# One attention projection less in the expert stage: value and output weights multiplied on the chip

## The chip, the core and the metric

The kernel runs on one NeuronCore of a Trainium2 chip. The metric is the device time of one execution in microseconds; the core's own span, from its first to its last instruction, is a little shorter. Engines are named as in the profile: PE is TensorE (matmuls; PEld its weight loads), DVE VectorE, ACT ScalarE, POOL GpSimd, SP SyncE, which issues the DMAs here.

## What is computed

A batch of 16 samples of 256 tokens with 128 features passes four blocks: a retention attention, an expert block, a two-layer transformer and a second expert block, each between a modulated layer norm and a gated residual. The change touches the second one, the expert stage, and puts preparation into the first. Its attention has one head of width 128:

```python
q = x @ Wq + bq
k = x @ Wk + bk
v = x @ Wv + bv
attn = jax.nn.softmax(jnp.einsum('bqh,bkh->bqk', q, k) * scale, axis=-1)
a = jnp.einsum('bqk,bkh->bqh', attn, v) @ Wo + bo
x = x + a
gates = jax.nn.softmax(x @ Wg + bg, axis=-1)
hmid = jax.nn.relu(jnp.einsum('bsh,ehd->bsed', x, W1) + b1)
eout = jnp.einsum('bsed,edh->bseh', hmid, W2) + b2
y = jnp.einsum('bse,bseh->bsh', gates, eout)
return x + y
```

Eight experts of width 512 act on every token. Rows of attn sum to one, so `attn @ (x Wv + bv) Wo + bo` is the same as `attn @ (x (Wv Wo)) + (bv Wo + bo)`.

## The kernel before

The four stages follow each other. Within each, every engine's program is written out by hand step by step, and semaphores tie the engines together; an engine takes its instructions in the order written, so one that waits holds up all behind it. Every stage is a software pipeline: step `i` works on several samples at once, each at another point of its way ("lag").

**Retention stage** (`pe_a`, `act_a`, `dve_a`, `pool_a`; steps 0 to 21). For the sample at lag 4, ACT copies the attention output out of PSUM (L480) and squares it (`sqA`, L483). PE waits for the square and sums it over each head with four matmuls of two columns (L413, into bank 7), after which come the products for the sample at lag 2 (`product`, L260 to L262), the attended values (L392 to L398), the transposes of a norm (L332) and the rest. In steps 7 to 14 ACT also splits the experts' weights (L505). The retention stage's last steps carry early parts of the expert stage.

**Expert stage** (`pe_b`, `act_b`, `dve_b`, `pool_b`, `sp_b`). Samples go in pairs through the experts: a pair's hidden layer has 32 chunks of 128 rows by 512 tokens. Each chunk takes two fp32 products, each in three passes over high and low halves: W1 chunk (L260 to L262 from `xp_hi`, `xp_lo`) and, three slots later, W2 chunk (the same lines, from `hi_b`, `lo_b`). A step `i` has 16 slots `k`, one W1 chunk and one W2 chunk each. Per slot ACT makes two ReLU evictions (`r_b` L916, `hi_b` L917), DVE their difference (`lo_b`, L1042); every fourth slot DVE multiplies an expert's output by its gate (L1035) and POOL adds it up (L1078). Chunks start with step 3; steps 1 and 2, the loop's head, have attention work only, and dummy matmuls (`UNREAD`, L730).

Beside the chunks, written into fixed slots, each step carries the attention of one sample (`atts`, lag 1), and the end of the one before (`outs`, lag 2; the first step of each lag takes samples 0 and 1 together):

- slot 1: q and k projections on PE (L744), ACT evicts them; slot 4: scores (L750), DVE takes the maxima
- slot 5: v projection on PE (L758), DVE copies v; slot 6: Exp on ACT (L876); slot 7: DVE scales P (L982)
- slot 10: PE transposes P (L780), ACT evicts it (L885); slot 13: attended values on PE (L802), ACT adds bv and evicts them as `at_b` (L898)
- in the next step, slot 8: output projection on PE (L774), DVE adds bo and the stage's input to make `xpT` (L987); slot 10: ACT makes `xp_hi` (L892); slot 11: PE's logits (L792), DVE's bias (L1005), `xp_lo` (L1009) and softmax parts; slot 13: Exp of the logits on ACT (L903); slot 14: gates on DVE (L1021 to L1025)
- slot 14: PE transposes the normalised input of a later sample (L332), ACT makes `hT` (or `h2T`) of it (L907)

PE starts a pair's W1 chunks when `xp_lo` of both samples is there (`SB["xl"]`). The two low halves `w1_lo`, `w2_lo` of the experts' weights are made by DVE near the loop's head (L948).

The order that ties the head together is this one, in ACT's slot 13:

```python
for a in atts if k == 13 else ():
    act.wait_ge(SB["av"], SB.n("av", a + 1))
    nc.scalar.activation(at_of[a], v_bank[a][:, 0:T], ...)
for o in outs if k == 13 else ():
    act.wait_ge(SB["lg"], SB.n("lg", o * 3 + 3))
    nc.scalar.activation(lg_b[:, 2, :, :], lg_b[:, 1, :, :], ACT.Exp)
```

## Time and profile before

| | |
|---|---|
| median of 3 runs | 1317.11 us (1313.64 to 1318.54) |
| profiled execution | 1321.44 us |
| its span | 1319.7 us |
| mean granted TensorE clock | 0.956 of 2.4 GHz |
| PE, DVE, ACT, POOL busy | 1198.9, 997.0, 942.3, 501.9 us |
| retention stage, expert loop | to about 190 us, 205 to about 625 us |

The page shows one profiled execution. Its busy times are unions of intervals; a matmul's recorded length overlaps the next one's, so that starts of neighbouring matmuls tell their pace and recorded lengths don't. The granted clock has two levels, 0.50 (1.2 GHz) and 1.00 (2.4 GHz). In a timeline a row shows start, length, engine, line, operation and, in brackets, for how long the engine stood idle ahead of it and what released it. An fp32 matmul is recorded as two pieces (x2), a transpose as one.

### The profile page before, as it was taken

The numbers are of one execution on the slowest core, as the hardware profiler recorded it, in microseconds if no ns is written. First come the engines' busy times: TensorE is split into PE (matmuls) and PEld (weight loads), VectorE is DVE, ScalarE is ACT, GpSimd is POOL, SyncE is SP. The second block draws the span as 40 slices with busy tenths as digits, with TensorE's granted clock in tenths as the row PEclk, the third lists the DMA queues.
The fourth block names the chain that finished last, engine by engine and source line by source line (L and its number), as shares of the span: only waits on it lengthen the run. The fifth ranks groups of instructions, "written<-read, shape, count | busy, mean of one in ns | idle before, by whom it ended". The sixth has DMA issues, their size and how long they took to land.

```text
span 1319.7 us, 25516 instructions
## 1 busy us (share of the span) xinstructions
PE 1198.9 (91%) x7780; PEld 990.0 (75%) x7780; DVE 997.0 (76%) x2940; ACT 942.3 (71%) x2309; POOL 501.9 (38%) x669
## 2 busy tenths in 40 slices
PE   4999878999999999999488999999868998999997
PEld 2899867888888888888357778888666666778886
DVE  4788756767776767667689999999857887577675
ACT  1356336888888888888257889888838988456665
POOL 1355513332332323333544331232255651245555
PEclk7899979999999999999689999999969999889999
DMA  8000003212212222122100000000000000000000
GB/s 293 4 9 10 10 3 143 45 45 42 41 39 43 45 41 44 40 47 53 32 13 14 17 13 1 4 9 8 9 20 18 18 14 1 1 13 19 20 19 26
DMA packets 42615, 42.45 MB, mean 32 GB/s; under 512 B 4320, under 2 KB 41440, under 8 KB 42096
## 3 DMA queue, kind: packets, MB, share of 16 engines
q1 hardware_dynamic: 42480, 40.82, 12.3%
q8 instruction: 64, 1.05, 0.3%
q14 instruction: 71, 0.58, 0.1%
HBM read 38.48 MB, written 2.33 MB: 31 GB/s over the span
## 4 chain that ended last, share of the span: by engine, by line
PE 64%; DVE 12%; issue 12%; POOL 6%; ACT 5%; DMA 1%; POOLq 0%; DVEq 0%; ACTq 0%
PE bank L260 13%; PE bank L261 12%; PE bank L262 12%; PE bank L1255 4%; PE bank L1634 4%; PE bank L1188 2%; POOL w_b L641 2%; DVE w_d L1772 2%; PE bank L1200 2%; PE bank L1211 2%; PE bank L332 2%; PE bank L1265 1%; ACT w_a L1654 1%; DVE st L287 1%; DVE xn L324 1%
## 5 line engine op out<-in xcount | busy, mean ns | idle before, releaser
L1042 DVE TENSOR_TENSOR lo_b<-w_ab,hi_b 128x512 fp32r<-128x512 f32 x256 | 206.2, 808 | 117.1 <-ACT hi_b L917 115.2
L916 ACT ACTIVATE w_ab<-bank,pb 128x512 f32<-128x512 f32 x256 | 176.5, 689 | 48.3 <-PE bank L262 31.0
L1078 POOL TENSOR_TENSOR summed_b<-summed_b,w_b 128x512 f32<-128x512 f32 x56 | 97.4, 1740 | 215.9 <-DVE w_b L1035 215.9
L917 ACT ACTIVATE hi_b<-bank,pb 128x512 fp32r<-128x512 f32 x256 | 174.9, 683 | 0.0
L308 POOL TENSOR_TENSOR ve<-mv,epsilons 128x2 f32<-128x2 f32 x128 | 28.9, 226 | 270.1 <-DVE mv L291 269.8
L260 PE MATMUL bank<-xp_hi,w_hi 128*128 128x512 f32 x256 | 117.6, 459 | 0.0
L1989 POOL TENSOR_TENSOR w_a<-w_a 128x512 f32<-128x512 f32 x64 | 83.0, 1296 | 87.8 <-ACT w_a L1728 87.4
L260 PE MATMUL bank<-hi_b,w_hi 128*128 128x512 f32 x256 | 101.9, 398 | 0.7 <-DVE lo_b L1042 0.7
L261 PE MATMUL bank<-xp_lo,w_hi 128*128 128x512 f32 x256 | 101.6, 397 | 0.0
L262 PE MATMUL bank<-xp_hi,w_lo 128*128 128x512 f32 x256 | 101.3, 396 | 0.0
L261 PE MATMUL bank<-lo_b,w_hi 128*128 128x512 f32 x256 | 100.8, 394 | 0.0
L262 PE MATMUL bank<-hi_b,w_lo 128*128 128x512 f32 x256 | 100.7, 393 | 0.0
L311 POOL TENSOR_TENSOR rs<-ve,nhalf 128x2 f32<-128x2 f32 x128 | 90.7, 708 | 10.0
L1712 ACT ACTIVATE w_a<-bank 128x512 f32<-128x512 f32 x72 | 43.0, 597 | 67.8 <-PE bank L262 66.8
L332 PE MATMUL bank<-pm,xn 128*128 128x128 f32 x256 | 50.6, 290 | 37.8 <-DVE xn L324 31.2
L1634 PEld LDWEIGHTS bank<-pd,w_e 128*128 128x128 f32 x576 | 76.1, 193 | 6.5 <-issue 0.4
L1634 PE MATMUL bank<-pd,w_e 128*128 128x128 f32 x576 | 76.8, 277 | 0.2 <-ACT w_a L1728 0.2
L1293 ACT ACTIVATE w_a<-bank,w_d 128x256 f32<-128x256 f32 x128 | 58.9, 472 | 22.4 <-DVE w_d L1360 21.4
L1921 DVE SCALAR_TENSOR_TENSOR w_e<-w_a,bank 128x512 f32<-128x512 f32 x72 | 49.4, 685 | 32.1 <-ACT w_a L1712 32.1
L1728 ACT ACTIVATE w_a<-bank,w_d 128x128 f32<-128x128 f32 x256 | 72.5, 373 | 0.6 <-PE bank L1634 0.3
L260 PE MATMUL bank<-h_hi,w_hi 128*128 128x512 f32 x144 | 64.7, 449 | 8.6 <-DVE w_e L1930 8.6
L1654 ACT ACTIVATE w_a<-bank,w_d 128x256 f32<-128x256 f32 x128 | 61.1, 502 | 12.9 <-DVE w_d L1772 12.9
(275 smaller groups left out, 3537.4 us busy)
## 6 DMA issues: line engine op xcount, KB each, us to landing
G_b<-gates SPq DMA_DIRECT2D x128, 128.0 KB, 4.0
pw<-in_pw SPq DMA_DIRECT2D x1, 4096.0 KB, 14.1
gate<-modrow SPq DMA_DIRECT2D x64, 64.0 KB, 2.9
modb<-modrow SPq DMA_DIRECT2D x32, 128.0 KB, 2.9
X<-in_x SPq DMA_DIRECT2D x4, 512.0 KB, 10.9
out<-X SPq DMA_DIRECT2D x8, 256.0 KB, 2.9
pd<-in_pd SPq DMA_DIRECT2D x1, 1993.0 KB, 10.1
pa<-in_pa SPq DMA_DIRECT2D x1, 1921.5 KB, 10.3
```

Of the source, the lines that this page charges most:

```text
L260: nc.tensor.matmul(out, w_hi, x_hi, start=start, stop=False)
L261: nc.tensor.matmul(out, w_hi, x_lo, start=False, stop=False)
L262: return nc.tensor.matmul(out, w_lo, x_hi, start=False, stop=stop)
L311: nc.gpsimd.tensor_tensor(out=rs[k][:, p, :], in0=(msq[k] if rms else ve[k])[:, p, :], in1=nhalf[:, 0:NT], op=ALU.pow).then_inc(L["rs"], 1)
L332: ins = nc.tensor.transpose(bank[:, t * 128:(t + 1) * 128], xn[k][:, p, t, :], ident)
L916: nc.scalar.activation(r_b[:, g % 3, :], h_banks[g % 3][:, :], ACT.Relu, bias=bias)
L917: nc.scalar.activation(hi_b[:, c % 4, :], h_banks[g % 3][:, :], ACT.Relu, bias=bias)\
L1042: nc.vector.tensor_tensor(out=lo_b[:, c % 4, :], in0=r_b[:, (m * CHUNKS + c) % 3, :], in1=hi_b[:, c % 4, :].bitcast(fp32), op=ALU.subtract)\
L1078: nc.gpsimd.tensor_tensor(out=summed_b[m % 2], in0=src, in1=gated_b[:, e % 2, :], op=ALU.add).then_inc(SBP["s"], 1)
L1634: ins = nc.tensor.matmul(banks[4 + q][:, t * 128:(t + 1) * 128], hidd[:, q, t * 128:(t + 1) * 128], w2D[:, e, :], start=True, stop=True)
L1654: nc.scalar.activation(Pd[:, h, t, :], banks[h][:, t * T:(t + 1) * T], ACT.Exp, bias=tiny_d[:, 0, b % 2, q:q + 1], accum_out=tiny_d[:, 1, ...
L1989: nc.gpsimd.tensor_tensor(out=summed[:, m % 2, :, :], in0=summed[:, m % 2, :, :], in1=scaled[:, k % 2, :, :], op=ALU.add).then_inc(SF["acc ...
```

## The change

It multiplies Wv by Wo once on the chip, in steps 15 and 16 of the retention stage, into the buffer that `at_b` had (`wvT`, then `wvo`), and bv by Wo plus bo into one column (`bvo`). The v projection then takes `wvo`, and the attended values are already what the output projection gave. The output projection, its eviction `at_b` and their semaphores go. The add that makes `xpT` reads the attended values from PSUM directly, in slot 15 of the sample's own step; `xp_hi` moves to slot 2 and `xp_lo` to slot 3 of the next step. The logits stay in slot 11.

```diff
+        FOLD_STEP = 15
+        wvT, wvo = at_bt[:, 0:128], at_bt[:, 128:256]
+        fold_mm, fold = sem("fold_mm"), sem("fold")
...
# pe_a, lag 4, ahead of the two-column matmuls
                     pe.wait_ge(SA["sq"], SA.n("sq", b + 1))
                     pe.wait_ge(SA["og"], SA.n("og", b))
+                    if s.i == FOLD_STEP:
+                        pe.wait_ge(in_b, 32)
+                        nc.tensor.transpose(banks[7][:, 0:128], col(PACK_B, pb, "wv"), ident).then_inc(fold_mm, 1)
+                        pe.wait_ge(fold, 1)
+                    if s.i == FOLD_STEP + 1:
+                        bv = columns(PACK_B, "bv").start
+                        nc.tensor.matmul(banks[7][:, 0:128], wvT, col(PACK_B, pb, "wo"), start=True, stop=True)
+                        nc.tensor.matmul(banks[7][:, 128:130], col(PACK_B, pb, "wo"), pb[:, bv:bv + 2],
+                                         start=True, stop=True).then_inc(fold_mm, 1)
+                        pe.wait_ge(fold, 2)
...
# act_a, behind the square
                     nc.scalar.activation(sqA, oS, ACT.Square).then_inc(SA["sq"], 1)
+                    if s.i == FOLD_STEP:
+                        act.wait_ge(fold_mm, 1)
+                        nc.scalar.activation(wvT, banks[7][:, 0:128], ACT.Copy).then_inc(fold, 1)
+                    if s.i == FOLD_STEP + 1:
+                        act.wait_ge(fold_mm, 2)
+                        nc.scalar.activation(bvo, banks[7][:, 128:129], ACT.Identity, bias=col(PACK_B, pb, "bo"))
+                        nc.scalar.activation(wvo, banks[7][:, 0:128], ACT.Copy).then_inc(fold, 1)
...
# pe_b
                     for a in atts if k == 5 else ():
                         if a > 1:
-                            pe.wait_ge(SB["at"], SB.n("at", a))
+                            pe.wait_ge(SB["xp"], SB.n("xp", a))
+                        pe.wait_ge(fold, 2)
                         for t in range(NT):
                             ins = nc.tensor.matmul(v_bank[a][:, t * 128:(t + 1) * 128],
-                                                   hT_of[a][:, t * 128:(t + 1) * 128], col(PACK_B, pb, "wv"),
+                                                   hT_of[a][:, t * 128:(t + 1) * 128], wvo,
                                                    start=True, stop=True)
-                    for o in outs if k == 8 else ():
-                        pe.wait_ge(SB["v"], SB.n("v", max(o + 2, 3)))
-                        pe.wait_ge(SB["at"], SB.n("at", o + 1))
-                        nc.tensor.matmul(v_bank[o][:, 0:T], col(PACK_B, pb, "wo"), at_of[o], start=True, stop=True)\
-                            .then_inc(SB["wo"], 1)
...
# act_b
-                    for o in outs if k == 10 else ():
+                    for o in outs if k == 2 else ():
                         act.wait_ge(SB["xp"], SB.n("xp", o + 1))
...
-                    for a in atts if k == 13 else ():
-                        act.wait_ge(SB["av"], SB.n("av", a + 1))
-                        if a > 1:
-                            act.wait_ge(SB["wo"], SB.n("wo", a))
-                        nc.scalar.activation(at_of[a], v_bank[a][:, 0:T], ACT.Identity, bias=col(PACK_B, pb, "bv"))\
-                            .then_inc(SB["at"], 1)
...
# dve_b: xp_lo, from slot 11 (outs) to slot 3 (outs)
+                    for o in outs if k == 3 else ():
+                        dve.wait_ge(SB["xh"], SB.n("xh", o + 1))
+                        nc.vector.tensor_tensor(out=xp_lo[:, o // 2 % 2, o % 2, :], in0=xpT[:, o // 2 % 2, o % 2, :],
+                                                in1=xp_hi[:, o // 2 % 2, o % 2, :].bitcast(fp32),
+                                                op=ALU.subtract).then_inc(SB["xl"], 1)
...
# dve_b: the add into xpT, from slot 8 (outs) to slot 15 (atts)
-                    for o in outs if k == 8 else ():
-                        dve.wait_ge(SB["wo"], SB.n("wo", o + 1))
...
+                    for a in atts if k == 15 else ():
+                        dve.wait_ge(SB["av"], SB.n("av", a + 1))
+                        dve.wait_ge(SBP["s"], SBP.n("s", (a // 2 - 2) * E0 + 1))
+                        nc.vector.scalar_tensor_tensor(out=xpT[:, a // 2 % 2, a % 2, :], in0=v_bank[a][:, 0:T],
+                                                       scalar=bvo, in1=hT_of[a],
+                                                       op0=ALU.add, op1=ALU.add).then_inc(SB["xp"], 1)
```

How the instructions stand, at the three places that the prediction speaks of. Lines behind the change are up to 19 higher than before it.

PE, the loop's head, step 2: before, from the v projection of sample 2 to the transposes of the next input (L730 are the dummies, L780 turns P, L792 are the logits, L802 the attended values).

```order
L758 MATMUL bank<-pb,h2T 128x128 x2
L774 MATMUL bank<-at_b,pb 128x256
L774 MATMUL bank<-summed_b,pb 128x256
L730 MATMUL bank<-pm 128x128 x8
L780 MATMUL bank<-pm,w_ab 128x128 x4
L792 MATMUL bank<-pb,xpT 128x8 x4
L730 MATMUL bank<-pm 128x128 x2
L802 MATMUL bank<-w_ab,vt 128x256 x2
L332 MATMUL bank<-pm,xn 128x128 x2
```

The same piece now:

```order
L778 MATMUL bank<-at_b,h2T 128x128 x2
L749 MATMUL bank<-pm 128x128 x8
L795 MATMUL bank<-pm,w_ab 128x128 x4
L807 MATMUL bank<-pb,xpT 128x8 x4
L749 MATMUL bank<-pm 128x128 x2
L817 MATMUL bank<-w_ab,vt 128x256 x2
L333 MATMUL bank<-pm,xn 128x128 x2
```

The two output projections are gone, and the v projection takes its weights from at_b's buffer; the rest stands as it did.

DVE, a step of the loop, slots 7 to 11, before:

```order
L1035 SCALAR_TENSOR_TENSOR w_b<-bank,pb,G_b 128x512
L1042 TENSOR_TENSOR lo_b<-w_ab,hi_b 128x512
L987 SCALAR_TENSOR_TENSOR xpT<-bank,pb,hT 128x256
L996 TENSOR_TENSOR yt<-bank,gate 128x512
L1042 TENSOR_TENSOR lo_b<-w_ab,hi_b 128x512 x2
L324 TENSOR_SCALAR xn<-X,mv,rs 128x128 x2
L1042 TENSOR_TENSOR lo_b<-w_ab,hi_b 128x512
L1005 TENSOR_TENSOR w_b<-bank,pb 128x16
L1009 TENSOR_TENSOR xp_lo<-xpT,xp_hi 128x256
L1013 TENSOR_REDUCE w_b<-w_b 128x2
```

The same slots now:

```order
L1045 SCALAR_TENSOR_TENSOR w_b<-bank,pb,G_b 128x512
L1052 TENSOR_TENSOR lo_b<-w_ab,hi_b 128x512
L1004 TENSOR_TENSOR yt<-bank,gate 128x512
L1052 TENSOR_TENSOR lo_b<-w_ab,hi_b 128x512 x2
L325 TENSOR_SCALAR xn<-X,mv,rs 128x128 x2
L1052 TENSOR_TENSOR lo_b<-w_ab,hi_b 128x512
L1013 TENSOR_TENSOR w_b<-bank,pb 128x16
L1017 TENSOR_REDUCE w_b<-w_b 128x2
```

The add into xpT (slot 8) and xp_lo (slot 11) have left this place.

DVE, slots 14 to 3 behind it, before:

```order
L1021 TENSOR_REDUCE w_b<-w_b 128x2
L1023 RECIPROCAL w_b<-w_b 128x2
L1025 TENSOR_TENSOR w_b<-w_b 128x2x8
L1042 TENSOR_TENSOR lo_b<-w_ab,hi_b 128x512
L1035 SCALAR_TENSOR_TENSOR w_b<-bank,pb,G_b 128x512
L1042 TENSOR_TENSOR lo_b<-w_ab,hi_b 128x512 x4
L1035 SCALAR_TENSOR_TENSOR w_b<-bank,pb,G_b 128x512
```

The same slots now:

```order
L1025 TENSOR_REDUCE w_b<-w_b 128x2
L1027 RECIPROCAL w_b<-w_b 128x2
L1029 TENSOR_TENSOR w_b<-w_b 128x2x8
L1052 TENSOR_TENSOR lo_b<-w_ab,hi_b 128x512
L1036 SCALAR_TENSOR_TENSOR xpT<-bank,bvo,hT 128x256
L1045 SCALAR_TENSOR_TENSOR w_b<-bank,pb,G_b 128x512
L1052 TENSOR_TENSOR lo_b<-w_ab,hi_b 128x512 x4
L968 TENSOR_TENSOR xp_lo<-xpT,xp_hi 128x256
L1045 SCALAR_TENSOR_TENSOR w_b<-bank,pb,G_b 128x512
```

The add stands ahead of slot 15's gated multiply, and xp_lo ahead of slot 3's.

PE, the retention stage, step 16: before, from the output projection of the retention (L463) over the scores (L375) to the first product.

```order
L463 MATMUL bank<-pa,w_a 128x128 x4
L375 MATMUL bank<-qk 128x256 x4
L375 MATMUL bank<-qk 128x128 x4
L413 MATMUL bank<-pa,w_a 128x2 x4
L260 MATMUL bank<-wa_hi,ha_hi 128x256
```

The same piece now, where pb holds the weights and at_b's buffer the transposed Wv:

```order
L477 MATMUL bank<-pa,w_a 128x128 x4
L379 MATMUL bank<-qk 128x256 x4
L379 MATMUL bank<-qk 128x128 x4
L421 MATMUL bank<-pb,at_b 128x128
L422 MATMUL bank<-pb 128x2
L427 MATMUL bank<-pa,w_a 128x2 x4
L261 MATMUL bank<-wa_hi,ha_hi 128x256
```

Between scores and sums stand a matmul of Wv by Wo and one of Wo by the bias columns; in step 15 it is one transpose (L417).

## Rows read from the trace of the kernel before

**Rows 1.** The page's first part: busy time, share of the span, instructions.
```profile
PE 1198.9 (91%) x7780; PEld 990.0 (75%) x7780; DVE 997.0 (76%) x2940; ACT 942.3 (71%) x2309; POOL 501.9 (38%) x669
```

**Rows 2.** Windows, us: PE, PEld, DVE, ACT, POOL busy, PE clock, DMA share, GB/s.
```profile
158.00:161.40 3.40, 2.31 (x34) 1.87 (x28) 3.40 (x9) 0.00 (x0) 0.76 (x1) 1.00 0.10 24
161.40:168.20 6.80, 5.03 (x28) 4.22 (x27) 2.19 (x6) 0.73 (x2) 2.15 (x2) 0.50 0.00 0
192.90:198.00 5.10, 3.40 (x19) 2.82 (x19) 1.11 (x3) 1.93 (x6) 0.00 (x0) 1.00 0.00 0
209.20:212.60 3.40, 3.40 (x10) 2.63 (x9) 0.90 (x2) 2.64 (x7) 0.00 (x0) 0.50 0.99 407
230.00:586.00 356.00, 356.00 (x1651) 291.31 (x1650) 256.74 (x528) 305.78 (x572) 111.92 (x81) 1.00 0.22 43
```

**Rows 3.** Waits of PE, 230 to 640 us: total, times, longest.
```profile
PE bank L768 <- POOL summed_b L1078: 2.2, 1, 2.2
```

**Rows 4.** Timeline of PE around L774 in the loop: start, length, instruction.
```profile
412.41 0.39 PE L262 MATMUL bank<-hi_b,w_lo 128*128 128x512 f32 x1
412.64 0.59 PE L774 MATMUL bank<-at_b,pb 128*128 128x256 f32 x2
412.88 0.58 PE L260 MATMUL bank<-xp_hi,w_hi 128*128 128x512 f32 x1
413.30 0.41 PE L261 MATMUL bank<-xp_lo,w_hi 128*128 128x512 f32 x1
```

**Rows 5.** Tile at_b: ns min/median/max, first and last start.
```profile
L774 PE MATMUL bank<-at_b,pb x30: 377/377/483, 198.0 to 574.2; 128*128 128x256 f32 x30
```

**Rows 6.** Timeline of PE at the loop's head.
```profile
202.03 0.58 PE L792 MATMUL bank<-pb,xpT 128*128 128x8 f32 x4 [0.36 <-DVE w_b L1005]
...
203.00 1.03 PE L802 MATMUL bank<-w_ab,vt 128*128 128x256 f32 x4
205.02 0.41 PE L332 MATMUL bank<-pm,xn 128*128 128x128 f32 x2 [0.99 <-DVE w_b L1005]
...
208.05 0.52 PE L734 MATMUL bank<-pm,w_b 128*16 128x128 f32 x2 [1.77 <-ACT h2T L907]
```

**Rows 7.** Timeline of DVE, then of ACT, at the loop's head.
```profile
200.42 0.87 DVE L987 SCALAR_TENSOR_TENSOR xpT<-bank,pb,hT 128x256 f32<-128x256 f32 x2
...
204.74 0.17 DVE L1005 TENSOR_TENSOR w_b<-bank,pb 128x16 f32<-128x16 f32 x1 [1.74 <-ACT w_b L903]
...
205.46 1.28 DVE L948 TENSOR_TENSOR w_lo<-pw,w_hi 128x512 fp32r<-128x512 f32 x2
...
204.06 0.47 ACT L898 ACTIVATE at_b<-bank,pb 128x256 f32<-128x256 f32 x1 [1.50 <-PE bank L802]
204.44 0.20 ACT L903 ACTIVATE w_b<-w_b 128x16 f32<-128x16 f32 x1
207.33 0.22 ACT L903 ACTIVATE w_b<-w_b 128x16 f32<-128x16 f32 x1 [2.69 <-DVE w_b L1025]
```

**Rows 8.** Timeline of DVE around slot 15; PE's product in slot 2.
```profile
426.24 0.75 DVE L1035 SCALAR_TENSOR_TENSOR w_b<-bank,pb,G_b 128x512 f32<-128x512 f32 x1
427.04 0.69 DVE L1042 TENSOR_TENSOR lo_b<-w_ab,hi_b 128x512 fp32r<-128x512 f32 x1
428.44 0.97 DVE L1042 TENSOR_TENSOR lo_b<-w_ab,hi_b 128x512 fp32r<-128x512 f32 x1 [0.71 <-ACT hi_b L917]
...
430.70 0.40 PE L260 MATMUL bank<-hi_b,w_hi 128*128 128x512 f32 x1
```

**Rows 9.** Windows: steps 15 and 16 of the retention stage.
```profile
132.50:142.50 10.00, 9.87 (x111) 8.99 (x110) 8.72 (x24) 4.91 (x9) 5.82 (x7) 1.00 0.04 11
```

**Rows 10.** Timeline of ACT, then of PE, step 15 of the retention stage.
```profile
132.85 0.63 ACT L483 ACTIVATE w_a<-w_a 128x512 f32<-128x512 f32 x1
...
133.53 1.05 PE L413 MATMUL bank<-pa,w_a 128*128 128x2 f32 x8
```

**Rows 11.** The page's groups of instructions: busy, mean ns.
```profile
L1728 ACT ACTIVATE w_a<-bank,w_d 128x128 f32<-128x128 f32 x256 | 72.5, 373 | 0.6 <-PE bank L1634 0.3
```

More of the change, by code:

```diff
@@ L196, in build @@
         bq_scaled = sb("bq_scaled", [128, 1])[:, :]
+        bvo = sb("bvo", [128, 1])[:, :]
         w_a, _, w1_hi_f, w1_lo_f, h2_hi_f, h2_lo_f, w_ab, xp_hi_flat, xp_lo_flat, hi_flat, lo_flat = overlaid(
@@ L672, in build @@
         PT_b = w_ab[:, 2048:2560].rearrange("p (c n) -> p c n", c=NT)
-        at_b = at_bt[:, :]
         hi_b = hi_flat[:, :].rearrange("p (a n) -> p a n", a=4)
@@ L691, in build @@
         PT_of = [w_b[:, 1280:1792].rearrange("p (c n) -> p c n", c=NT) if a == 1 else PT_b for a in range(B)]
-        at_of = [summed_flat[:, 3 * T:4 * T] if a == 1 else at_b for a in range(B)]
         sums_of = [tiny_b[:, 7, :] if a == 1 else tiny_b[:, 2, :] for a in range(B)]
@@ L696, in build @@
         own = [1 if a == 1 else 0 for a in range(B)]
-        SB = signals("qk_mm qk v_mm v s_mm mx ex:2 rc p:2 pt_mm pt av at wo xp xh xl lg_mm lg:3 ex2 gt:3 "
+        SB = signals("qk_mm qk v_mm v s_mm mx ex:2 rc p:2 pt_mm pt av xp xh xl lg_mm lg:3 ex2 gt:3 "
                      "gT_mm gT", "b_")
@@ L983, in step @@
                                                     ALU.mult).then_inc(SB["p"], 1)
-                    for o in outs if k == 8 else ():
-                        dve.wait_ge(SB["wo"], SB.n("wo", o + 1))
-                        dve.wait_ge(SBP["s"], SBP.n("s", (o // 2 - 2) * E0 + 1))
-                        nc.vector.scalar_tensor_tensor(out=xpT[:, o // 2 % 2, o % 2, :], in0=v_bank[o][:, 0:T],
-                                                       scalar=col(PACK_B, pb, "bo"), in1=hT_of[o],
-                                                       op0=ALU.add, op1=ALU.add).then_inc(SB["xp"], 1)
                     if k == 8 and pair_done(i) is not None:
@@ L1007, in step @@
                                                 in1=bgB, op=ALU.add).then_inc(SB["lg"], 1)
-                        dve.wait_ge(SB["xh"], SB.n("xh", o + 1))
-                        nc.vector.tensor_tensor(out=xp_lo[:, o // 2 % 2, o % 2, :], in0=xpT[:, o // 2 % 2, o % 2, :],
-                                                in1=xp_hi[:, o // 2 % 2, o % 2, :].bitcast(fp32),
-                                                op=ALU.subtract).then_inc(SB["xl"], 1)
                         dve.wait_ge(SB["lg"], SB.n("lg", o * 3 + 1))
```

## The prediction

> **What bounds the kernel now.** I read the page's busy times first: PE has 91% of the span, DVE 76%, ACT 71% [rows 1]. Such a share is a mean over stages, and the change lies in two places: two steps of the retention stage (132 to 149 us) and the expert stage (190 to 625 us). So the question is what ends last there. In the expert loop the windows show PE busy in all 356.00 us from 230 to 586, at a granted clock of 1.00 (2.4 GHz), with ACT at 305.78 and DVE at 256.74 [rows 2]. The waits of PE from 230 to 640 hold one entry, 2.2 us ahead of the last pair's output transposes; none stands inside the loop [rows 3]. So what PE no longer issues in the loop leaves the span, as long as ACT and DVE still deliver in time. The loop's head, 190 to 209 us, is different: there PE stands idle for what ACT and DVE do in turn [rows 6, 7]. In the retention stage PE is nearly solid again, 9.87 of 10.00 us [rows 9].
>
> **Term 1, the projection L774, 14 times in the loop.** The change removes one fp32 matmul 128x256 per sample. Two of the 16 stand ahead of the loop (samples 0 and 1), 14 inside. Neighbouring products start 0.23 us apart (412.41 to 412.64). With L774 between, the next starts at 412.88 and the one behind it, held up, at 413.30 [rows 4]. From L774's start to 413.30 is 0.66, less 0.23 that the product needs anyway: 0.43 us. 14 x 0.43 = **6.0 us**. Bounds: 14 x 0.24 = 3.4, if only the distance to the next start counts; 14 x 0.48, the longest of its 30 recorded pieces, = 6.7 [rows 4, 5]. I take 0.43, the distance between two full-speed stretches.
>
> **What the loop drops or moves beside that.** ACT loses the eviction L898, 0.47 us [rows 7], and its wait for PE in slot 13. That gives nothing, since PE waits for no ACT step in the loop [rows 3]. xp_hi goes from slot 10 to slot 2 and xp_lo from slot 11 to slot 3; only the next pair's products read them, and these get later relative to them. The add that makes xpT goes from slot 8 to the end of slot 15, where DVE has the gated multiply (0.75) and lo_b (0.69) [rows 8]. What it waits for, the attended values, PE issues two slots earlier, so it doesn't wait; it pushes both back by its own 0.48 or less (two adds took 0.87 [rows 7]). lo_b of slot 15 ends at 427.73, and its first reader, in slot 2, starts at 430.70 [rows 8]. Of these 2.97 us 0.48 is used. I cost it at nothing; the cover is that slack, and without it 0.48 would fall on PE 14 times. PE's own added waits (on xpT ahead of the v projection, and on the fold) are over long before PE comes there.
>
> **Term 2, the loop's head.** ACT's queue held the eviction of sample 2 (204.06, after 1.50 us of waiting for PE's L802 of 203.00), and behind it Exp of sample 0's logits (204.44). Only then may DVE add sample 1's logits (204.74). Behind that come PE's transposes (205.02), DVE's two w2_lo pieces (205.46, 1.28 long), the gates, Exp of sample 1 (207.33), hT of sample 3 and, at 208.05 after 1.77 us of idleness, PE's next work [rows 6, 7]. Without the eviction the first Exp waits for the logits alone. I walk it with the same durations. hT of sample 2 comes 0.15 earlier, as no eviction stands ahead of it; the two xpT adds are gone from their old place; normalisation then waits for POOL's rsqrt and ends near 201.3. Sample 0's logits are ready near 202.0, Exp at 202.2, sample 1's at 202.8, w2_lo to 204.0, gates to 204.5, Exp to 204.8, hT to 205.25, PE at 205.3. Against 208.05 that is 2.7 us, of which I take **2.6**. Bounds: 0 (another wait in this chain that I don't see) and 3.0.
>
> **Term 2b, the clock at the same place.** Behind that idle stretch the granted clock is 0.50 (1.2 GHz) from 209.2 to 212.6 [rows 2]; there products start 0.43 apart instead of 0.23. Eight such gaps, counting the attention matmuls and the first product as two, cost 8 x 0.20 = 1.6 us. With the change PE's wait shrinks from 1.77 to some 0.8 us. From 192.9 to 198 PE was busy for only 3.40 of 5.10 us and kept 1.00 [rows 2], so I take the fall as gone: **1.6 us**. Against it: the dummy matmuls now start about 1.6 us earlier, and PE then waits some 1.5 us for P near 199. Bounds: 0 and 1.6.
>
> **Term 3, the fold, in steps 15 and 16 of the retention stage.** It puts PE -> ACT -> PE between ACT's square L483 and PE's sums L413. In step 15 ACT ends at 133.48 and PE starts at 133.53 [rows 10], so a release costs about 0.05. Step 15: one transpose (two took 0.41 [rows 6]; I take 0.30), 0.05, an eviction 128x128 (0.37 by L1728 [rows 11]), 0.05: 0.77. Step 16: a matmul 128x128 and one 128x2, four recorded pieces, as L792's four of 0.58 [rows 6], 0.6; the 128x1 eviction (about L903's 0.20 [rows 7]), partly beside the 0.37 behind it, 0.5; releases 0.1: 1.2. Together **+2.0 us**. Nothing covers it: PE has 0.13 us to spare in ten [rows 9], and everything that PE does in those steps except the scores stands behind L413. Bounds: +1.0 (should PE's own chain have slack towards the stage's end) and +3.0.
> Here a rule speaks against the change. The trace first: from 158 to 161.4 PE was busy for 2.31 of 3.40 us, and the clock, 1.00 until then, was 0.50 for the 6.80 us behind it [rows 2]. Stalls of 0.8 and 1.2 us beside the two-column matmuls L413 are of that size. The Trainium skill, TensorE: Matmul & The Clock Gate, Part 1, says that activity releases the throttle and idleness brings it back, judged by a monitor that runs free of the kernel's start. By that page the same stalls could lose nothing in one execution and a stretch at half clock in the next. From rows: 3.4 us at 0.50, as from 209.2 to 212.6, laid on solid PE work cost 1.7 us, and the sum would be -6.5 instead of -8.2.
>
> **Sum.** -6.0 - 2.6 - 1.6 + 2.0 = **-8.2 us**. The profiled execution took 1321.44 us (its span is 1319.7), 4.3 above 1317.11, the median of the three runs. Its own sum is 1313.2; against the median it is **1308.9 us**, 0.62% less.
>
> **Rivals.**
> A. The clock falls all the same, at the loop's head or beside a fold stall. For: the two falls of [rows 2]. Against: 192.9 to 198 in the same rows. One fall: 1310.5; two: 1312.2. Chance 0.28.
> B. The head gains nothing: w2_lo on DVE or POOL's rsqrt holds the chain, and the clock falls as before. For: normalisation now stands right behind POOL. Against: ACT's wait at 204.06 is the one that ended last. -6.0 + 2.0 = -4.0: 1313.1. Chance 0.14.
> C. Slower: DVE in slots 14 to 0 becomes the bound. For: a lo_b took 0.97 there (428.44 [rows 8]), and slot 15 now holds 0.48 + 0.75 + 0.69 = 1.92 us of DVE, while six products of 0.23 take PE 1.4. Against: the slack of 2.97. It decides from where lo_b of slot 15 or 0 comes more than 2.5 us late beyond the added 0.48. Then the add and the gated multiply fall on PE in each step, 14 x 1.23 = 17.2; with the sum above +9.0: 1326.1. Chance 0.05.
> D. The projection's time doesn't leave the loop, because ACT paces it (86% busy there): -2.6 - 1.6 + 2.0 = -2.2, 1314.9. Against: ACT gets 0.47 shorter per sample and idles 50 of 356 us [rows 2]. Chance 0.03.
> The forecast holds 0.50.
>
> **How the numbers follow.** The forecast's own range, with L774 between 3.4 and 6.7 and the fold between 1.0 and 3.0, is 1307.2 to 1312.5; A and B reach to 1313.1. With a microsecond or two for the scatter of a median (the three runs span 4.9 us), the range is 1304.0 to 1314.5. It leaves out C, D and the tails. 0.5% is 6.6 us, about what a measurement of this kernel can tell from no change; it lies at 1310.5. Below it: most of the forecast (0.45), half of A (0.14), little of B (0.03): 0.62. Slower by over 0.5%: C, 0.05. The rest is 0.33.
>
> **What would show it.** In the loop a sample (one q and k projection to the next) takes 26.6 us instead of 27.1, PE without a wait. Term 2: PE's wait ahead of the gates' transposes under 1 us, and a granted clock of 1.00 through the first expert products. Term 3: in the two steps L413 starts some 0.8 and 1.2 us behind the square's end. Wrong: PE waits for lo_b in slots 1 to 3 (C); a wait for Exp, w2_lo or rsqrt at the head as long as before (B); a clock of 0.50 between 132 and 150 us (A); fold stalls above 1.5 us each.

## The result, and the profile after

The changed kernel takes 1310.47 us (median; 1306.59 to 1316.52) against 1319.48 us for the kernel before on the same chip: ratio 0.9934, 95% interval 0.9923 to 0.9945, so 9.0 us or 0.66% less. The forecast was 1308.9 us within 1304.0 to 1314.5. It stood on a median of 1317.11 from three runs; from 1319.48 the forecast change of -8.2 leads to 1311.3. The sum came out; two of its steps did not.

The page's first lines of the changed kernel, for [rows 1]. L413, L483, L774 and the others of before stand some 10 to 20 lines lower now: L413 is L427, L734 is L753, L768 is L788, L1042 is L1052.
```profile
span 1304.7 us, 25433 instructions
...
PE 1182.5 (91%) x7753; PEld 977.5 (75%) x7753; DVE 1005.4 (77%) x2940; ACT 934.6 (72%) x2296; POOL 503.9 (39%) x669
```
The two spans differ by 15.0 us, more than the medians by 9.0. What lies outside the changed stretch scatters with the clock of each execution, so all readings below are distances between two instructions in one trace: from the retention stage's step 14 (L413, now L427) over sample 2's, 3's and 4's first scores to the output transposes L768, now L788. That whole stretch was 510.70 us and is 503.15, -7.55. Behind it the two traces have 683.6 us at a mean clock of 0.95 before and 676.9 at 0.96 now, with the same instructions. The 1.5 us by which the medians differ more than the stretch are not accounted for.

Windows of the changed kernel, for [rows 2] and [rows 9]: us, then PE, PEld, DVE, ACT, POOL busy, PE clock, DMA share, GB/s.
```profile
230.00:586.00 356.00, 356.00 (x1654) 292.02 (x1653) 267.27 (x532) 304.50 (x569) 111.17 (x83) 1.00 0.21 44
132.50:142.50 10.00, 9.17 (x99) 8.07 (x91) 8.11 (x23) 4.73 (x11) 5.59 (x7) 1.00 0.04 12
200.00:203.00 3.00, 1.17 (x10) 1.11 (x10) 2.36 (x15) 0.60 (x1) 0.89 (x2) 1.00 0.00 0
203.50:207.10 3.60, 3.60 (x13) 2.90 (x12) 3.00 (x12) 0.78 (x2) 0.00 (x0) 0.54 0.21 38
207.10:211.10 4.00, 4.00 (x20) 3.30 (x19) 0.89 (x2) 3.65 (x10) 0.00 (x0) 1.00 0.95 391
```
The loop is as solid as it was: PE busy for 356.00 of 356.00 us, without a wait until the L788 of the end (2.2 us, as in [rows 3]). A pair of its steps, 27.07 and 27.50 before, takes 26.57 and 26.99. At the head the clock fell after all, though at another place: behind 1.17 us of work in 200 to 203. In the products behind PE's next work, where it was 0.50 before (209.20 to 212.60 in [rows 2]), it is now 1.00 (207.10 to 211.10).

The fold's two steps, for [rows 10]. Timelines of PE, then of ACT, of the changed kernel (L417, L421, L422 and L500, L503, L504 are the fold):
```profile
132.76 0.33 PE L417 MATMUL bank<-pm,pb 128*128 128x128 f32 x1
133.46 1.05 PE L427 MATMUL bank<-pa,w_a 128*128 128x2 f32 x8 [0.37 <-ACT at_b L500]
...
141.58 0.49 PE L421 MATMUL bank<-pb,at_b 128*128 128x128 f32 x2
141.90 0.28 PE L422 MATMUL bank<-pb 128*128 128x2 f32 x2
142.70 0.50 PE L427 MATMUL bank<-pa,w_a 128*128 128x2 f32 x3 [0.52 <-ACT at_b L504]
```
```profile
132.08 0.63 ACT L497 ACTIVATE w_a<-w_a 128x512 f32<-128x512 f32 x1
133.13 0.28 ACT L500 ACTIVATE at_b<-bank 128x128 f32<-128x128 f32 x1 [0.42 <-PE bank L417]
...
140.90 0.63 ACT L497 ACTIVATE w_a<-w_a 128x512 f32<-128x512 f32 x1
142.22 0.26 ACT L503 ACTIVATE bvo<-bank,pb 128x1 f32<-128x1 f32 x1 [0.70 <-PE bank L422]
142.38 0.27 ACT L504 ACTIVATE at_b<-bank 128x128 f32<-128x128 f32 x1
```
The square ends at 132.71 and 141.53; L427 follows 0.75 and 1.17 us later, where it followed after 0.05. Three steps of the stage take 26.20 us instead of 24.38, +1.82.

The head, for [rows 6, 7]. Timelines of PE and ACT of the changed kernel, then the first scores of samples 2 and 3 in the kernel before:
```profile
196.63 1.13 PE L769 MATMUL bank<-qk 128*128 128x256 f32 x4 [0.26 <-ACT qk L874]
...
201.47 0.66 PE L795 MATMUL bank<-pm,w_ab 128*128 128x128 f32 x4 [1.48 <-DVE w_ab L996]
...
202.83 0.58 PE L807 MATMUL bank<-pb,xpT 128*128 128x8 f32 x4 [0.36 <-DVE w_b L1013]
203.27 1.08 PE L749 MATMUL bank<-pm 128*128 128x128 f32 x4
204.15 1.91 PE L817 MATMUL bank<-w_ab,vt 128*128 128x256 f32 x4
...
207.25 0.38 PE L753 MATMUL bank<-pm,w_b 128*16 128x128 f32 x2
...
211.12 1.02 PE L769 MATMUL bank<-qk 128*128 128x256 f32 x4
```
```profile
203.13 0.21 ACT L912 ACTIVATE w_b<-w_b 128x16 f32<-128x16 f32 x1 [0.37 <-DVE w_b L1019]
205.83 0.22 ACT L912 ACTIVATE w_b<-w_b 128x16 f32<-128x16 f32 x1 [2.48 <-DVE w_b L1029]
```
```profile
195.72 1.13 PE L750 MATMUL bank<-qk 128*128 128x256 f32 x4 [0.26 <-ACT qk L859]
...
213.73 1.02 PE L750 MATMUL bank<-qk 128*128 128x256 f32 x4
```
Exp (L912) now waits for the logits alone, and PE's next work (L753, the old L734) follows without the 1.77 us of idleness. Instead PE waits 1.48 for P, and L817 takes 1.91 at the lower clock where L802 took 1.03. Sample 2's scores to sample 3's: 18.01 us before, 14.49 after, -3.52. Its two halves: from sample 2's scores to PE's next work 12.33 us before and 10.61 now, -1.72; from there to sample 3's scores (L769) 5.68 and 3.88, -1.80, now at a clock of 1.00.

The next step gives some back: 28.31 before, 29.25 after, +0.94. Waits of PE there, then the timelines of DVE and of POOL, in the changed kernel, and DVE's first gated product in the kernel before:
```profile
222.34 0.66 PE L795 MATMUL bank<-pm,w_ab 128*128 128x128 f32 x4 [1.38 <-DVE w_ab L996]
...
224.51 0.50 PE L261 MATMUL bank<-hi_b,w_hi 128*128 128x512 f32 x1 [0.81 <-DVE lo_b L1052]
```
```profile
218.89 3.39 DVE L996 TENSOR_SCALAR w_ab<-w_ab,w_b 128x256 f32<-128x256 f32 x2
223.11 0.75 DVE L1045 SCALAR_TENSOR_TENSOR w_b<-bank,pb,G_b 128x512 f32<-128x512 f32 x1 [0.83 <-issue]
```
```profile
218.24 3.52 POOL L2084 TENSOR_SCALAR pd<-pd 128x1152 f32<-128x1152 f32 x1 [1.29 <-DMA rev<-in_rev]
```
```profile
224.75 0.75 DVE L1035 SCALAR_TENSOR_TENSOR w_b<-bank,pb,G_b 128x512 f32<-128x512 f32 x1 [0.67 <-PE bank L262]
```
Two things are late: P (L996 takes 3.39 us beside GpSimd's scaling of pd's w2, 218.24 to 221.76; elsewhere 0.62) and the first gated product L1045, which waits for "issue", that is for nothing that the profile shows. It reads G_b, which a DMA brings: the load landed at 223.03, 0.08 us ahead of it. Seen from sample 3's scores, this product starts 11.02 us behind them before (L1035 at 224.75) and 11.99 now, and the 0.97 between them is the 0.94 that the step lost.

### The profile page after: what moved, and what is told of

It reads as the page before. It is cut to its first block, busy times and chain, and to the rows that moved or that the text cites. A ratio compares the mean times of both kernels' runs of the same rounds, so it can differ in the third digit from the quotient of the medians.

```text
span 1304.7 us, 25433 instructions
## 1 busy us (share of the span) xinstructions
PE 1182.5 (91%) x7753; PEld 977.5 (75%) x7753; DVE 1005.4 (77%) x2940; ACT 934.6 (72%) x2296; POOL 503.9 (39%) x669
## 3 DMA queue, kind: packets, MB, share of 16 engines
q8 instruction: 64, 1.05, 0.3%
## 4 chain that ended last, share of the span: by engine, by line
PE 64%; DVE 13%; issue 11%; POOL 6%; ACT 5%; DMA 1%; POOLq 0%; DVEq 0%; ACTq 0%; SPq 0%
PE bank L261 13%; PE bank L262 12%; PE bank L263 12%; PE bank L1265 4%; PE bank L1644 4%; PE bank L1198 2%; POOL w_b L662 2%; DVE w_d L1782 2%; PE bank L1210 2%; PE bank L333 2%; PE bank L1221 2%; DVE st L288 1%; PE bank L1275 1%; DVE xn L325 1%; ACT w_a L1664 1%
## 5 line engine op out<-in xcount | busy, mean ns | idle before, releaser
L1052 DVE TENSOR_TENSOR lo_b<-w_ab,hi_b 128x512 fp32r<-128x512 f32 x256 | 212.3, 836 | 101.3 <-ACT hi_b L926 100.7
L1088 POOL TENSOR_TENSOR summed_b<-summed_b,w_b 128x512 f32<-128x512 f32 x56 | 94.2, 1683 | 217.5 <-DVE w_b L1045 217.5
L261 PE MATMUL bank<-xp_hi,w_hi 128*128 128x512 f32 x256 | 114.0, 445 | 0.0
L312 POOL TENSOR_TENSOR rs<-ve,nhalf 128x2 f32<-128x2 f32 x128 | 94.5, 738 | 10.0
```

What stands on the lines that cost most here:

```text
L261: nc.tensor.matmul(out, w_hi, x_hi, start=start, stop=False)
L312: nc.gpsimd.tensor_tensor(out=rs[k][:, p, :], in0=(msq[k] if rms else ve[k])[:, p, :], in1=nhalf[:, 0:NT], op=ALU.pow).then_inc(L["rs"], 1)
L1052: nc.vector.tensor_tensor(out=lo_b[:, c % 4, :], in0=r_b[:, (m * CHUNKS + c) % 3, :], in1=hi_b[:, c % 4, :].bitcast(fp32), op=ALU.subtract)\
L1088: nc.gpsimd.tensor_tensor(out=summed_b[m % 2], in0=src, in1=gated_b[:, e % 2, :], op=ALU.add).then_inc(SBP["s"], 1)
```

## The experiments

All numbers in one table: the ratio to the kernel before on the same chip with its interval, the median, and the distances in each profiled execution. "Fold" is from L413 of step 14 to that of step 17; "head" and "first" are the distances between the first scores of samples 2 and 3, and 3 and 4; "steps" the pair of later steps; "whole" is step 14 to the output transposes.
```
kernel        ratio [95%]             median   fold   head   first  steps        whole
before        1                       1319.48  24.38  18.01  28.31  27.07 27.50  510.70
the change    0.9934 [0.9923,0.9945]  1310.47  26.20  14.49  29.25  26.57 26.99  503.15
after_again   0.9895 [0.9880,0.9909]  1307.52  27.70  14.46  32.36  26.57 26.99  507.98
proj_back     0.9990 [0.9973,1.0006]  1319.39  26.19  14.47  29.56  26.99 27.43  509.05
fold_only     0.9976 [0.9960,0.9992]  1317.61  26.20  18.04  28.12  26.99 27.43  511.96
exp_first     0.9957 [0.9943,0.9972]  1314.68  24.39  15.30  29.60  27.07 27.50  507.67
pad_only      0.9970 [0.9953,0.9987]  1315.69  24.38  17.98  28.24  26.99 27.43  508.03
halve_split   0.9940 [0.9918,0.9963]  1310.47  26.20  14.62  29.76  26.57 26.99  501.97
fold_17       0.9921 [0.9905,0.9938]  1309.28  25.07  14.46  32.18  26.57 26.99  502.65
warm          0.9953 [0.9931,0.9975]  1313.56  26.18  14.02  32.79  26.57 26.99  504.44
dve_steps     1.0054 [1.0033,1.0075]  1326.65  26.19  14.48  32.47  see there    521.75
gates_first   0.9897 [0.9881,0.9912]  1305.72  26.17  14.47  26.57  26.57 26.99  500.69
before_gates  0.9978 [0.9968,0.9988]  1314.92  24.39  18.02  27.07  27.07 27.50  510.18
best          0.9886 [0.9868,0.9904]  1303.32  25.06  14.05  26.57  26.57 26.99  498.15
```
The kernel before had medians of 1317.20 to 1320.19 beside these. The unaltered changed kernel came out 9.0 us below it once and 12.7 us once (after_again), with intervals that do not meet, so a difference of medians is good to some 4 us and the distances to a few hundredths; where they differ the distances decide. Two places change the clock from one execution to another. In the emptying pipeline, 159 to 171 us, it was 0.72 in the kernel before and 0.95 in pad_only, worth 1.5 us. In the first full step it fell in four of the profiled executions, which is the 32 in that column.

**after_again**, the changed kernel unaltered.

> The changed kernel as it is, on the same chip as the three beside it. My theory: 8 to 9 us faster than before (-9.0 so far), made of the projections -6.9 (0.49 per sample by the two traces), the loop's head -3.5, the first step of the loop +0.9, the fold +1.8. The rival, projections alone (14 x 0.43 = 6.0, head nothing, fold +1.8), gives -4.2.

It repeats the head within 0.03 and the later steps within 0.06. Its median is 12.7 us below the kernel before and not 8 to 9, while the profiled execution lost time: the clock fell beside the fold. In 141 to 151 us it was 0.83, and step 16 to 17 took 9.61 us instead of 8.13. That is rival A of the prediction, seen. Windows of after_again, for the fold and the first full step:
```profile
141.00:151.00 10.00, 9.48 (x86) 8.95 (x88) 6.11 (x17) 3.95 (x9) 3.13 (x3) 0.83 0.03 8
222.00:232.00 10.00, 8.05 (x25) 6.32 (x26) 8.25 (x14) 3.75 (x7) 4.93 (x6) 0.66 0.34 76
```
In the other execution the clock fell at neither place. So far the trace agrees with the Trainium skill, TensorE: Matmul & The Clock Gate, Part 1, by which the monitor runs free of the kernel's start: the same stalls, 0.37 and 0.52 us, lost nothing once and 1.5 us once.

**proj_back**, the changed kernel with one projection put back on PE, read by nobody:
```diff
+ for o in outs if k == 8 and i >= 3 else ():
...
+     nc.tensor.matmul(v_bank[o][:, 0:T], col(PACK_B, pb, "wo"), hT_of[o], start=True, stop=True)
```
(A wait for the bank's last reader stands ahead of it.)


> The changed kernel, with an fp32 matmul 128x256 put back at slot 8 of each of the 14 loop steps that have a sample at lag 2; its result is overwritten unread. My theory: +6.0 to +6.9 us against the changed kernel (0.43 to 0.49 each), a loop step 27.0 us again where it is 26.57. Rival, that part of the 0.49 came from what ACT and DVE no longer do: under 0.43 each, +5 or less.

The steps get 0.42 and 0.44 longer and the whole stretch 5.90 us. The median rises by 8.9 us, 3 more than the stretch; only the distance is taken. The first full step, in which PE waits anyway, gives back 0.31, the thirteen behind it the rest.

**fold_only**, the kernel before with the lines of the fold in PE's and ACT's steps 15 and 16 and the tile bvo, whose products nobody uses:
```diff
+ bvo = sb("bvo", [128, 1])[:, :]
+ FOLD_STEP = 15
...
+ nc.tensor.matmul(banks[7][:, 0:128], wvT, col(PACK_B, pb, "wo"), start=True, stop=True)
```

> Before, plus the fold alone in steps 15 and 16 of the retention stage, its results unused. My theory: +1.8 us against before (0.70 + 1.11 in the two steps), the distance from the square's end to L413 being 0.75 and 1.17 us. Rival, that it is hidden in PE's or ACT's slack: 0. Rival, that its stalls make the clock fall in the retention stage: +3.5, with a granted clock of 0.50 between 132 and 152 us.

The fold costs +1.82 there too, and 0.03 at the head. The median came out 2.6 us below that of the kernel before and not 1.8 above it; the whole stretch grew by 1.26. Its loop, whose instructions are the old ones, ran in 26.99 and 27.43, which nobody had expected.

**exp_first**, the kernel before with the two blocks of ACT's slot 13 exchanged:
```diff
+ for o in outs if k == 13 else ():
+     act.wait_ge(SB["lg"], SB.n("lg", o * 3 + 3))
+     act.wait_ge(SB["gt"], SB.n("gt", o * 3))
+     nc.scalar.activation(lg_b[:, 2, :, :], lg_b[:, 1, :, :], ACT.Exp).then_inc(SB["ex2"], 1)
  for a in atts if k == 13 else ():
...
- for o in outs if k == 13 else ():
```


> Before, with the two blocks of ACT's slot 13 exchanged: Exp of the logits ahead of the eviction at_b. All projections stay. My theory of the head, that the eviction's wait held Exp and all behind it: the scores of step 3 come 2 to 3.5 us earlier after those of step 2 than the 18.01 of before, and the time falls by as much. Rival, that the head's gain comes from the two projections and the two adds that are gone from it: 18.0 stays, time unchanged. In the loop nothing changes by either.

The head falls to 15.30, -2.71, with the clock at 1.00 from 190 to 235 us. Of this 1.0 stands ahead of PE's next work (11.31 us from sample 2's scores instead of 12.33) and 1.7 behind it (3.98 instead of 5.68), where the products now run at 1.00. So the order of ACT's queue held the head, and the clock's fall went with it; the rest of the change adds 0.8 more. The step behind the head grew here too, to 29.60, +1.29, so that head and first full step together gained 1.4.

**pad_only**, the kernel before with one unused tile:
```diff
+ bvo = sb("bvo", [128, 1])[:, :]
```


> The kernel before with one more tile of 128x1 floats declared and never used, so that whatever is declared behind it lies 4 bytes further on in each partition; nothing is computed differently. It asks why the loop's steps became 0.49 shorter in the changed kernel where the put-back projection gave back 0.42 to 0.44 only, and why the kernel before with the fold alone ran its steps in 26.99 and 27.43 instead of 27.07 and 27.50 although its loop's instructions were the old ones. Theory (place): the steps follow where the tiles lie; this kernel runs them in 26.99 and 27.43 and ends 0.9 to 1.2 us earlier. Rival (chance of the execution, or something that the fold itself leaves behind): 27.07 and 27.50 as in the kernel before, time within 1 us of it.

26.99 and 27.43: the theory of place holds. From sample 4's scores to the output transposes it is 1.05 us shorter. pad_only and fold_only, which have this tile and the old loop, both run so; before, exp_first and before_gates, which lack it, keep 27.07 and 27.50. PE waits for nothing in either; the difference is spread in hundredths over back-to-back products. What in the address does it was not tried.

**fold_17**, the changed kernel with the fold two steps later:
```diff
- FOLD_STEP = 15
+ FOLD_STEP = 17
```


> The changed kernel, with the fold in steps 17 and 18 of the retention stage instead of 15 and 16. There TensorE waits 0.63 and 1.03 us for the square's successors anyway as the pipeline drains. Theory (what the fold costs is TensorE's and ScalarE's own time where nothing waits, 0.70 and 1.11 us): behind those waits it costs 0 to 0.8 us instead of 1.8, so the whole is 1.0 to 1.8 us shorter than the changed kernel. Rival (the chain from the square through ScalarE's copies to the next weights is what the waits were made of): it costs the same 1.8 there, and the time is unchanged within 0.3 us.

Steps 17 and 18 show 0.37 and 0.52 of waiting as before, but from step 14 to sample 0's first scores fold_17 takes 56.03 us and pad_only, which has no fold and met the same clock, 56.04. The fold is free there. PE's timeline of fold_17, then of pad_only:
```profile
158.82 1.05 PE L427 MATMUL bank<-pa,w_a 128*128 128x2 f32 x8 [0.52 <-ACT at_b L504]
159.80 0.44 PE L396 MATMUL bank<-w_a,vt 128*64 128x128 f32 x4
```
```profile
157.80 1.05 PE L414 MATMUL bank<-pa,w_a 128*128 128x2 f32 x8
159.88 0.44 PE L393 MATMUL bank<-w_a,vt 128*64 128x128 f32 x4 [1.03 <-DVE w_a L565]
```
What L427 comes later is taken from the 1.03 that PE waited for DVE anyway.

**dve_steps**, additions of 128x512 on DVE behind the xpT addition in slot 15, 2, 3, 5 and 7 of them in three steps each, none of them read:
```diff
+ for _ in range({4: 2, 5: 2, 6: 2, 7: 3, 8: 3, 9: 3, 10: 5, 11: 5, 12: 5, 13: 7, 14: 7, 15: 7}.get(i, 0)):
+     dve.wait_ge(filler, filled[0])
+     nc.vector.tensor_tensor(out=scratch[:, :], in0=pb[:, 0:512], in1=pb[:, 0:512], op=ALU.add)\
+         .then_inc(filler, 1)
```

> The changed kernel, with unread additions of 128x512 on VectorE behind its addition for xpT in slot 15 (more work, none of it used): 2 in steps 4 to 6 of the expert loop, 3 in 7 to 9, 5 in 10 to 12, 7 in 13 to 15, each about 0.7 us. It asks for the cover that the prediction gave to the work that VectorE took over: 2.97 us at its product for lo_b, 0.48 used. Theory (the cover is that size): the steps keep 26.57 and 26.99 with 2 and 3 (1.4 and 2.1 us), lose 0.8 to 1.2 each with 5 (3.5 us against the 2.5 left) and 2.2 to 2.6 with 7. Rival (VectorE is nearer to the bound than that, because what is late behind slot 15 isn't made up in the slots that follow): the steps lose time with 2 or 3 already, 0.3 to 1 us each. Rival (VectorE has more room): none is lost with 5.

With 2 and 3 the steps keep 26.57 and 26.99. With 5, 3.59 us long, they take 27.80, 28.27, 27.84: 1.23 to 1.28 more. With 7, 5.04 us, 29.71, 2.72 more; the next, 30.51, also lost clock behind its wait of 2.12. Both give 2.3 us of room, where the prediction had 2.97 - 0.48 = 2.49. PE's timeline of dve_steps, the first steps with 5:
```profile
429.98 0.51 PE L264 MATMUL bank<-hi_b,w_hi 128*128 128x512 f32 x1 [0.67 <-DVE lo_b L1060]
458.25 0.51 PE L264 MATMUL bank<-hi_b,w_hi 128*128 128x512 f32 x1 [0.67 <-DVE lo_b L1060]
```
The engine and the tile are those of rival C: it is a real mechanism, 2.3 us away.

**warm**, 14 instead of 8 of PE's unread products in slot 10 of the first three steps:
```diff
- UNREAD = {4: 3, 10: 8, 13: 2}
+ UNREAD = {4: 3, 10: 14, 13: 2}
```

> The changed kernel with 14 instead of 8 of the unread 128x128 products that TensorE makes in slot 10 of the expert loop's first three steps (more work, none of it used). At the head of the loop TensorE has little between 202 and 206 us and its granted clock falls there, so that the products behind cost up to twice their time. Theory of the clock: with more work ahead the granted clock stays at 1.00 to the first expert products, the distance from sample 2's to sample 3's first scores goes from 14.5 to 13.5 to 14.0, and the whole is 0 to 1 us shorter. Rival (the head goes by ScalarE's and VectorE's chain of gates, not by TensorE): the distance stays at 14.4 to 14.6 whatever the clock, or grows by the six products' 0.6 us.

The clock stays at 1.00 in 201.4 to 209.4 us and the head falls to 14.02. The theory holds, for 0.47 us; in this execution the clock then fell in the first full step instead, and the median is 3.1 us above the changed kernel's, not below it. PE's next work in this head, of warm:
```profile
205.33 0.52 PE L753 MATMUL bank<-pm,w_b 128*16 128x128 f32 x2 [0.81 <-ACT h2T L916]
```
It stands 9.91 us behind sample 2's scores (12.33 before), and sample 3's scores 4.11 behind it (5.68 before): -2.42 and -1.57.

**halve_split**, GpSimd's halving of w2 in nine pieces:
```diff
+ if k == 9 and 4 <= i < 5 + E1:
+     w2 = col(PACK_D, pd, "w2")[:, (i - 4) * D:(i - 3) * D]
+     ins = nc.gpsimd.tensor_scalar(w2, w2, 0.5, None, ALU.mult)
```


> The changed kernel, with GpSimd's one scaling of the last stage's w2 (3.5 us in one instruction at the start of the loop's first full step) cut into nine of 128 columns, one in each of the next nine steps, in slot 9. Theory (the one long scaling slows VectorE's P products beside it from 0.62 to 3.39 us, and TensorE waits 1.38 and 0.81 us for it): the step that is now 29.25 comes down to 26.6 to 27.2, the nine steps with a piece gain at most 0.1 each, and the whole is 1.5 to 2.5 us shorter than the changed kernel. Rival (the 29.25 has another cause, a lower clock or the loads of the weights there): that step stays above 28.8 and the time is the same within 0.5 us.

My theory fell. DVE's timeline of halve_split:
```profile
217.45 0.69 DVE L996 TENSOR_SCALAR w_ab<-w_ab,w_b 128x256 f32<-128x256 f32 x2
222.18 0.75 DVE L1045 SCALAR_TENSOR_TENSOR w_b<-bank,pb,G_b 128x512 f32<-128x512 f32 x1 [4.04 <-issue]
```
L996 is back at 0.69, and L1045 starts no sooner: 12.50 us behind sample 3's scores, 11.99 in the changed kernel. The step stays at 29.76, as the rival had it. The halving had stood beside another wait, the one for G_b; the load landed at 222.10, 0.08 ahead of L1045.

**gates_first**, halve_split with the weights' loads behind the first gates:
```diff
- for l, pc_d in enumerate((pc0_d, pc1_d)):
-     sp.dma_start(pc[l][:, :], pc_d).then_inc(in_c, 16)
- sp.dma_start(tab_flat[:, :], pc_tab_d).then_inc(in_c, 16)
- sp.dma_start(pd[:, :], pd_d).then_inc(in_d, 16)
...
  for e in range(0, 5):
      load_gates(m, e)
+     if i == 3 and e == 1:
+         load_late(sp)
```
(load_late holds the lines taken out.)


> The changed kernel, with the loads of the later stages' weights (4.5 MB) issued behind the expert loop's first two loads of gates instead of ahead of its first store of gates, their halving on GpSimd one step later and the w2 of the last stage halved in nine pieces as in the run before. Three causes have been offered for the first full step of 29.25 us where the others take 26.6 to 27.0: GpSimd's long halving (it fell: without it VectorE waited 4.04 us instead of 0.83 ahead of the first product with a loaded gate, and the step stayed at 29.76), the clock, and the loads. Theory (loads): the first gates' store takes 8.7 us to land behind 2 MB of weights and their load back 3.9 more; with the weights behind them VectorE's first gated product is ready when TensorE is, the wait ahead of its lo_b falls from 0.81 (2.93 in the run before) to 0 to 0.3, the step comes to 26.6 to 27.2, and the whole is 1.8 to 2.8 us shorter than the changed kernel. Rival (the gates' way to memory and back is this long by itself): the wait stays above 2 us and the time within 0.5 us of the changed kernel's. Rival (the 4.5 MB only move their damage to the next gates): the first step gets short and the second one longer by the same.

The first full step takes 26.57 and PE waits for nothing in it. The run also moves GpSimd's halving a step back and cuts it in pieces; the pieces alone had gained nothing (halve_split), the later step was not tried alone. DMA issues with KB and median us to landing, of the changed kernel (200 to 226 us), then of gates_first (200 to 240):
```profile
pd<-in_pd SPq DMA_DIRECT2D x1, 1993.0 KB, 10.1
pc<-in_pc SPq DMA_DIRECT2D x2, 773.5 KB, 5.0
G_b<-gates SPq DMA_DIRECT2D x6, 128.0 KB, 3.9
tab<-in_tab SPq DMA_DIRECT2D x1, 256.0 KB, 6.1
gates<-w_b SPq DMA_DIRECT2D x2, 8.0 KB, 8.7
rev<-in_rev SPq DMA_DIRECT2D x1, 8.0 KB, 10.8
```
```profile
gates<-w_b SPq DMA_DIRECT2D x3, 8.0 KB, 1.5
```
The weights' loads are pd, pc twice, tab and rev, 3.8 MB (4.5 was said ahead of the run). The store of the gates, 8 KB, took 8.7 us to land behind them and takes 1.5 ahead of them. The Trainium skill, DMA: Bandwidth & Descriptors, Queues, rings and completion order, says that an engine's DMAs share its ring on each of the 16 DMA engines and are consumed in ring order; these two numbers agree.

**before_gates**, the same edit on the kernel before:

> The kernel before with the weights' loads behind the first two loads of gates and their halving one step later and in pieces, as gates_first did it to the changed kernel. It asks how much of what the change gained at the loop's head (3.52 us from sample 2's scores to sample 3's) the old place of the loads took back in the next step. Theory (the gates' way to memory and back, some 14 us behind the weights, ends at the same distance from sample 3's scores or later when the head gets shorter, so the change made it the bound): here sample 2's to 3's scores stays at 18.0, the next distance falls from 28.31 to 27.05 to 27.2, so the loads cost the kernel before 1.1 to 1.3 us where they cost the changed one 2.68, and the whole is 1 to 1.5 us shorter than before. Rival (the loads cost both kernels the same): the distance falls by 2 us or more, which the loop's own step of 27.07 doesn't allow, or not at all.

28.31 becomes 27.07. The loads cost the kernel before 1.24 us and the changed one 29.25 - 26.57 = 2.68, 1.44 more. Of these 0.97 is that the first gated product came forward by less than the head: from sample 2's scores to it 29.03 us before and 26.48 in the changed kernel, 2.55 less, where the head lost 3.52. The other 0.5 is the step's own work, 27.07 and 26.57, which got shorter inside a step that waits. The whole stretch is 0.52 shorter and not 1 to 1.5, as the emptying pipeline ran at 0.55 of the clock here (0.72 before).

**best**, fold_17, gates_first and warm together:

> The changed kernel with the fold in steps 17 and 18 of the retention stage (its two steps together cost 0.75 us there instead of 1.81), the loads behind the first gates and the halving in pieces, and 14 unread products in slot 10 of the loop's first three steps, which kept the granted clock at 1.00 at the head (14.02 us from sample 2's scores to sample 3's instead of 14.5). If the three add up: 14.0 and then 26.6 to 27.2 for the first full step, sample 4's scores 3.5 to 4.5 us earlier than in the changed kernel measured from the retention stage's step 14, and the whole 3 to 5 us shorter than the changed kernel, which is 12 to 14 us below the kernel before. If the clock falls in the first full step all the same, as it did with either of two of the three edits, 2 to 3 us of that are lost.

14.05, then 26.57, and 498.15 for the whole stretch, 5.00 less than the changed kernel: 1.92 up to sample 0's scores (the clock in 159 to 171 us was 0.72 in both), 0.44 in the head and 2.68 in the first full step. The three add up. At 1303.32 us, 0.9886 [0.9868, 0.9904], it is the fastest of all, 1.1% below the kernel before; against gates_first alone the intervals overlap.

## Why the prediction was right in its sum and wrong in two steps

**Term 1, -6.0.** Right: the put-back projection gives back 0.42 to 0.44 a step and 5.90 in all. The steps themselves fell by 0.49 to 0.51; the rest, 1.05 us by pad_only, is the new tile's place in memory, which the prediction did not have.

**What the loop moves, 0.** Right: the loop has no wait of PE for DVE, and the cover was true to 0.2 us (2.49 left, 2.3 by dve_steps). ACT lost 0.47 a sample, and no time came of it.

**Term 2, -2.6.** The mechanism was right: Exp behind ACT's eviction (exp_first). The term is the way to PE's next work, and there the changed kernel gained 1.72. With the clock held (warm) it is 2.42, and PE's wait is 0.81 where the prediction said 0.8.

**Term 2b, the clock kept at 1.00 for -1.6.** Half of it came. The fall behind PE's next work went, and that piece is 1.80 us shorter. But "I take the fall as gone" failed: the idle stretch that the prediction named against itself, PE's wait for P, took 1.48 us, and the clock was 0.54 in 203.5 to 207.1, ahead of PE's next work. There PE had little to do, so it cost 0.47 of the two terms and not 1.7.

**Terms 2 and 2b together** were -4.2, and -3.52 stand in the head's own step, with 0.15 more between the scores of samples 1 and 2. **What was missed** is the next step, and it cost the most: the prediction ended its walk at PE's next work, and did not ask what that work finds. It found gates still under way behind 3.8 MB of weights. By term 1 this step should have become 0.43 us shorter; it became 0.94 longer, 1.37 the wrong way, and without the loads in front it takes 26.57 (gates_first).

**Term 3, +2.0.** Right: 0.70 and 1.11 by the stalls, 1.82 by the distance; the walk from ACT through PE and back held to 0.1 us a step (0.75 against 0.77 and 1.17 against 1.2, behind the square's end). "Nothing covers it" was right for steps 15 and 16 and not for 17 and 18.

**The sum** by the trace's own stretches: +1.69 up to sample 2's scores (the fold, less the 0.15), -3.52 in the head, +0.94 in the first full step, -6.66 from there to the output transposes (thirteen projections, 5.6, and the place, 1.05): -7.55. The forecast was -8.2. Misses of 0.5 in the head and 1.4 behind it and an unforeseen gain of 1.05 nearly cancel: that the sum came this close is in part luck. Rival A, at 0.28, came, at a lower price than its 1.6: the clock fell at the head in the changed kernel, beside the fold in the other of its two profiled executions, and in the first full step in four of the twelve experiments. Rivals B, C and D did not come: the head gained, DVE kept 2.3 us of room, and ACT did not pace the loop.

## What to carry to other kernels

Where a head or a drain gets shorter, walk on past the point where the saved time appears, to the first thing that comes by DMA: it may come forward by less than the head does. Put small, urgent transfers ahead of megabytes of weights in the same queue, and place one-off work on a solid engine in the steps in which that engine waits anyway. Judge a term of one microsecond by distances in the trace, not by medians.

## What the runs showed of the hardware that was not expected

A tile of 4 bytes per partition, used by nobody, made each of the loop's steps 0.07 to 0.08 us shorter (27.07 and 27.50 to 26.99 and 27.43), with the same instructions and no wait. Its cause stays open.

DVE's L996, two multiplications by a scalar per partition of 128x256, took 3.39 us beside GpSimd's one of 128x1152 (3.52 us), and 0.69 without it (halve_split). The first of the two began 0.65 us behind GpSimd's start and ended 0.15 behind its end; the second took 0.45. In the kernel before it was one product of lo_b that took 2.59 us beside the same scaling. The Trainium skill, SBUF — State Buffer, Who interferes with whom, says that a DVE instruction in a mode that uses both of its port pairs, which tensor_scalar can enter, or one with two inputs from SBUF, shares a pair with GpSimd, and that the one that comes second is blocked until the other is done. The traces agree in that DVE's instruction ends 0.15 and 0.30 us behind GpSimd's; which mode L996 ran in no run here shows.

A clock fall is not fixed by the kernel's instructions: with the same ones the first full step took 29.25 in one execution and 32.36 in another. It fell there in four of the eleven profiled executions with waits of 0.7 to 2.9 us in that step, and in none of the three without (gates_first, before_gates, best). All four had the changed head and the old place of the loads (seven executions had both); none of the four kernels with the old head's projections and the old loads fell there. These are too few to give a chance of it.
